# Causal attention, first stage: the exponentials' upper triangle zeroed by GpSimd in place of mask matmuls, results behind a step's four scores

## The chip, the cores and the metric

The kernel runs on one core of a Trainium2 chip. The metric is the device time of one execution in microseconds (us). Five engines work side by side, each in the order of its own queue: TensorE (PE), VectorE (DVE), ScalarE (ACT), GpSimd (POOL) and SyncE (SP, which only issues DMAs here). They are kept in step by semaphores that are waited on by hand.

## The reference

The input is x of 8 batches, 512 positions and 128 features. First comes causal attention with 16 heads of 8 features, a residual and a layernorm; then six layers of local attention and feed-forward, and a second layernorm. The change touches only the first attention:

```python
wei = jnp.einsum('bqhd,bkhd->bhqk', q, k) * C ** (-0.5)
causal = jnp.tril(jnp.ones((T, T), dtype=bool))
wei = jnp.where(causal, wei, -jnp.inf)
wei = jax.nn.softmax(wei, axis=-1)
out = jnp.einsum('bhqk,bkhd->bqhd', wei, v)
...
x = _layernorm(x + _L0_attn_ref(x, L0_attn_Wq, L0_attn_Wk, L0_attn_Wv), axis=-1)
```

## The kernel before

**Tiling.** The heads are taken in four groups g of four (`G1` = 4, `GH` = 4). Each of the four heads r of a group has 32 rows of the array. The 512 positions are four blocks of 128. A batch b is walked in 16 steps q, with group g = q // 4 and key block k = q % 4.

**Two passes.** The softmax needs each query's maximum first.

1. `scores(b, g, x)` multiplies queries (stationary) by keys for query block i = x // 2 and two heads, over (i + 1) x 128 keys, and adds the causal mask to the last block with a matmul of the bf16 identity by the mask (L951). VectorE's `maxima` (L656) reduces each pair. There are eight x in a group; scores x may run once maximum x-2 is done.
2. When a group has its eight maxima, VectorE negates them (`place`, L663), TensorE turns them (`turn_maxima`, L965), and VectorE adds them to the queries' spare row (`join`, L670). Then `shifted(b, q, r)` multiplies keys (stationary) by these queries: scores with the query's maximum already taken off, with keys on the partitions, for key block k and queries k x 128 to 512 (L976), so 512, 384, 256 and 128 columns for k = 0 to 3. A mask matmul follows on the first 128 columns (L978). Two PSUM banks, 4 and 5, take turns: product r waits for the exponential of product r-2. ScalarE's exponential (L489) writes to `p1[:, q % 2, r]` in SBUF; the trace calls it p_vwin.
3. `results1(b, q)` multiplies the values by the four exponentials of a step (L991, in the trace eight records) and accumulates over k in bank 6. After a group, ScalarE copies bank 6 (`copy_results`, L480); results of the next group's k = 0 wait for that copy. TensorE turns it (`turn_results`), and VectorE divides by the sums (`divide`, L678 and L680).

**Order on TensorE in `attend`.** The first pass of group g+1 is woven into the second pass of group g: at step q scores 2k, shifted 0 and 1, results of step q-1, scores 2k+1, shifted 2 and 3; at k = 1 the turned results of the group before, at q = 2 the turned norm of the batch before, at k = 3 the turned maxima. In the last group of a batch, projections of the next batch (`project`, L931) take the place of the scores; ScalarE's `high_part` (L460, L463) and VectorE's `low_part` (L640) split them into two halves of a float. Then all eight scores of the next batch's group 0 follow.

**Layernorm of the batch.** VectorE takes `statistics(b)` at the batch's end (up to L702, vv1), GpSimd raises vv1 to the power -0.5 (L381, rs1), and VectorE's `norm(b)` (L707, and a copy, L711) stands in its queue behind the maximum x=2 of the next batch's group 1. `turn_normed` and ScalarE's `to_stream` follow. In the first stage GpSimd does nothing else: a loop of eight waits and powers.

From 578 us on comes the stage of six layers, in which GpSimd's products and powers (L404, L412, L415) work; the change leaves it alone.

Of the kernel before, what the change touches and what calls it, by code (L numbers as in the profile page):

```python
# [23 lines left out]
ALU = mybir.AluOpType  # L24
# [4 lines left out]
BF16 = mybir.dt.bfloat16  # L29

P = 128
B, T, C = 8, 512, 128
# [7 lines left out]
GH = P // SLOT  # L40
MAXROW = 3 * D1
MAXES = 2 * NT
QUADS = G1 * NT
# [4 lines left out]
H, D, WIN = 16, 64, 32  # L48
# [20 lines left out]
def constants():  # L69

    f = np.float32
    half = np.arange(0, D, 2, dtype=f)
    inv_freq = f(1.0) / f(10000.0) ** (half / f(D))
    t = np.arange(T, dtype=f)
    freqs = t[:, None] * inv_freq[None, :]
    base = (half + f(0.4 * D)) / f(1.4 * D)
    power = (t - T // 2) / f(WIN // 2)
    scale = base[None, :] ** power[:, None]
    cos, sin = np.cos(freqs), np.sin(freqs)
    rows = np.zeros((T, 2, 2, D), f)  # L80
    for i, s in enumerate((scale * f(QK_SCALE), f(1.0) / scale)):
        rows[:, 0, i, :] = np.concatenate([cos * s, cos * s], -1)

        rows[:, 1, i, :] = np.concatenate([sin * s, -sin * s], -1)
    rot = rows.reshape(NT, P, 4 * D).transpose(1, 0, 2).reshape(P, NT * 4 * D)
    q = np.arange(P)[:, None] % WIN + WIN
    k = np.arange(2 * WIN)[None, :]
    mask = np.where((q < k) | (q > k + WIN), f(NEG), f(0.0))
    first = mask.copy()
    first[:WIN, :WIN] = NEG  # L90
    causal = np.where(np.arange(P)[:, None] < np.arange(P)[None, :], f(NEG), f(0.0))
    row = np.arange(P)[:, None] % SLOT // D1
    at_max = np.arange(P)[:, None] % SLOT == MAXROW
    slots = np.arange(P)[:, None] // SLOT == np.arange(P // SLOT)[None, :]
    parts = np.concatenate([-(row == 1).astype(f), at_max.astype(f) - (row == 2), at_max.astype(f), slots], 1).astype(f)
    return {
        "rot": np.ascontiguousarray(rot.astype(f)),
        "masks": np.ascontiguousarray(np.concatenate([mask, first, causal, causal.T], 1).astype(f)),
        "ident": np.eye(P, dtype=f),
        "parts": np.ascontiguousarray(parts),  # L100
    }
# [25 lines left out]
def build(nc, x, wq1_d, wk1_d, wv1_d, wqkv_d, qs_d, ks_d, wo_d, lng_d, lnb_d, w1_d, b1_d, w2_d, b2_d,  # L127
          rot_d, masks_d, ident_d, parts_d, out):
    with ExitStack() as ctx:
        def sb(name, shape, dt=F32):  # L130
            return ctx.enter_context(nc.sbuf_tensor(name, shape, dt))

        def sem(name):
            return ctx.enter_context(nc.semaphore(name))
# [4 lines left out]
        ident = sb("ident", [P, P])  # L139
        identb = sb("identb", [P, P], BF16)  # L140
        identh = sb("identh", [P, P], F16)
        masks = sb("masks", [P, 4 * WIN + 2 * P])
        maskb = sb("maskb", [P, 4 * WIN + 2 * P], BF16)
        ones = sb("ones", [P, P])
        mean_w = sb("mean_w", [P, P])
        center = sb("center", [P, P])
# [84 lines left out]
        v1_done, v1_copied = sem("v1_done"), sem("v1_copied")  # L231
        s1_done, mx1_done, neg1_done, mt1_done, qm1_done = (
            sem("s1_done"), sem("mx1_done"), sem("neg1_done"), sem("mt1_done"), sem("qm1_done"))
        st1_done, exp1_done, pv1_done, ot1_copied, on1_done, rl1_done, part1_done = (
            sem("st1_done"), sem("exp1_done"), sem("pv1_done"), sem("ot1_copied"), sem("on1_done"), sem("rl1_done"),
            sem("part1_done"))
        ln1_chain, stats1_done, rs1_done = sem("ln1_chain"), sem("stats1_done"), sem("rs1_done")
        back1_done, stream_in = sem("back1_done"), sem("stream_in")

# [126 lines left out]
        @block.gpsimd  # L366
        def _(pool):
            pool.memset(stream[:], 0.0).then_inc(zeroed, 1)
            pool.memset(kT[:], 0.0).then_inc(zeroed, 1)
            pool.memset(ones[:], 1.0).then_inc(zeroed, 1)  # L370
            pool.memset(mean_w[:], 1.0 / C).then_inc(zeroed, 1)
            pool.memset(neghalf[:], -0.5).then_inc(zeroed, 1)
            pool.memset(wq1, 0.0).then_inc(zeroed, 1)
            pool.memset(wk1, 0.0).then_inc(zeroed, 1)
            pool.memset(v1, 0.0).then_inc(zeroed, 1)
            pool.memset(mnat, 0.0).then_inc(zeroed, 1)
            pool.wait_ge(zeroed, 9)
            pool.memset(v1[:, :, :, D1:D1 + 1], 1.0).then_inc(zeroed, 1)
            with pool.Fori(0, B) as b:
                pool.wait_ge(ln1_chain, b * 5 + 3)  # L380
                pool.tensor_tensor(rs1[:], vv1[:], neghalf[:, 0:NT], ALU.pow).then_inc(rs1_done, 1)  # L381

            def make_table(l):
                pool.wait_ge(qks_in, l * 32 + 32)
                pool.wait_ge(consts_in, 16 * N_CONST)
                need(pool, cos_done, (l - 1) * PER_LAYER)
                need(pool, sin_done, (l - 1) * PER_LAYER)
                pool.tensor_tensor(tab[:, l % 2], rot[:], qks[:].unsqueeze(1).broadcast_to([P, NT * 2, 2 * D]),
                                   ALU.mult).then_inc(tab_done, 1)

            def step(n):
                l, b, it, u, hf, j = unit_of(n)
                for f, v in feeds(n):
                    if v == 5:
                        pool.wait_ge(fv_done, f + 1)
                        need(pool, bc_done, f)
                        pool.tensor_tensor(frs[:], fv[:], neghalf[:, 0:NT], ALU.pow).then_inc(frs_done, 1)
                if n >= N:
                    return

                pool.wait_ge(raw_done, n + 1)
                pool.wait_ge(tab_done, l + 1)
                need(pool, add_done, n)
                pool.tensor_tensor(qs_.rearrange("p (a h) d -> p a h d", a=2),  # L404
                                   raw.rearrange("p (a h) d -> p a h d", a=2),
                                   tab[:, l % 2, 2 * j + 1, :].rearrange("p (a o d) -> p a o d", a=2, o=1)
                                   .broadcast_to([P, 2, HH, D]),
                                   ALU.mult).then_inc(sin_done, 1)

                pool.wait_ge(red_done, n + 1)  # L410
                need(pool, rn_done, n)
                pool.tensor_scalar(cl[:], ss[:], 1e-24, None, ALU.max).then_inc(clamp_done, 1)  # L412
                pool.wait_ge(clamp_done, n + 1)
                need(pool, norm_done, n)
                pool.tensor_tensor(rn[:], cl[:], neghalf[:], ALU.pow).then_inc(rn_done, 1)  # L415
                if l + 1 < DEPTH and b == 1 and u == 6:
                    make_table(l + 1)

            make_table(0)
            pool.tensor_tensor(center[:], ident[:], mean_w[:], ALU.subtract).then_inc(center_ready, 1)  # L420
            pool.wait_ge(stream_in, 2 * B)
            pool.wait_ge(tab_done, 1)
            for k, part in enumerate((vB[0:64, :, 1], vB[64:128, :, 0], vA[0:64, :, 1], vA[64:128, :, 0], vA[:, 0])):
                need(pool, v_zeroed, k)
                pool.memset(part, 0.0).then_inc(v_zeroed, 1)
            pool.wait_ge(v_zeroed, 5)
            for n in range(N + LAG):
                step(n)
            with pool.Fori(0, B) as b:
                pool.wait_ge(fin_var, b + 1)  # L430
                pool.tensor_tensor(rs1[:], vv1[:], neghalf[:, 0:NT], ALU.pow).then_inc(fin_rs, 1)
# [474 lines left out]
        def _(pe):  # L906
# [62 lines left out]
            def shifted(b, q, r):  # L969

                g, k = q // NT, q % NT
                e = (b * QUADS + q) * GH + r
                need(pe, exp1_done, e - 1)
                if k == 0:
                    pe.wait_ge(qm1_done, b * G1 + g + 1)
                nc.tensor.matmul(banks[:, 4 + r % 2, 0:T - k * P], kz[:, g, r, k * P:(k + 1) * P],  # L976
                                 qm1[:, g % 2, k * P:T], start=True, stop=False)
                nc.tensor.matmul(banks[:, 4 + r % 2, 0:P], identb[:], maskb[:, 4 * WIN + P:4 * WIN + 2 * P],  # L978
                                 start=False, stop=True).then_inc(st1_done, 1)

            def results1(b, q):

                g, k = q // NT, q % NT
                n = b * QUADS + q
                pe.wait_ge(exp1_done, n * GH + GH)
                if k == 0:
                    need(pe, ot1_copied, b * G1 + g)
                if q == 0:
# [26 lines left out]
            def attend(b, more):  # L1015

                for q in range(QUADS):
# [8 lines left out]
                            project(b + 1, m)  # L1026
                    shifted(b, q, 0)
                    shifted(b, q, 1)
                    if q:
                        results1(b, q - 1)  # L1030
                    if g + 1 < G1:
                        scores(b, g + 1, 2 * k + 1)
                    if ahead:
# [1 line left out]
                            project(b + 1, m)  # L1035
                    shifted(b, q, 2)
                    shifted(b, q, 3)
                    if g and k == 1:
                        turn_results(b, g - 1, more)
                    if q == 2 and not (isinstance(b, int) and b == 0):  # L1040
# [250 lines left out]
```

## Time and profile before

| | us |
|---|---|
| median of three runs | 4066.41 |
| lowest and highest | 4061.07, 4066.44 |
| the profiled execution | 4065.69 |
| its span on the core | 4063.9 |
| first stage, up to the last power | 578 |

Busy share of the whole span: PE 94%, VectorE 87%, ScalarE 73%, GpSimd 58%. The mean granted clock of TensorE is 0.981 of full speed. The first stage looks otherwise: in it GpSimd works only at its beginning and eight times for 1 us.

How to read it: times are from the span's start. A row of the timeline gives start, busy time, engine, line, operation, output and inputs with their shapes, how many instructions are merged, and in brackets the idle time before with what ended it. Matmuls are pipelined, so their busy time overlaps; the distance between starts shows what one occupies. Full speed is 2.4 GHz, half is 1.2.

### The profile page before, as it was taken

To read this page: it belongs to the slowest core of one execution; us is meant where nothing else is said; L and a number is where in the kernel's file an instruction comes from. 1 tells how busy PE (TensorE), PEld (TensorE's weight loads), DVE (VectorE), ACT (ScalarE), POOL (GpSimd) and SP (SyncE) were. 2 spreads that over 40 slices of the span, in tenths; PEclk is the share of its full clock that TensorE was granted. 3 is DMA by queue.
4 is the path that set the end of the run, shared out by engine and by line. 5 is a ranking of instruction groups with operands and counts; after the bars stand their busy time and mean duration, and the time that the engine had idled before them with its cause. 6 is when DMAs were issued, how large, how long until landed. Compare 5 with 4: busy or idle time off the path is not lost.

```text
span 4063.9 us, 104655 instructions
## 1 busy us (share of the span) xinstructions
PE 3803.4 (94%) x39020; PEld 2328.5 (57%) x39020; DVE 3516.5 (87%) x4720; ACT 2949.0 (73%) x4841; POOL 2339.6 (58%) x1242
## 2 busy tenths in 40 slices
PE   7887868999999999999999999999999999999995
PEld 3444435666666666666666666666666666666663
DVE  5656658999999999999999999999999999999995
ACT  4444446878777787877778777877778787777873
POOL 1000026766666666667666666666676666666662
PEclk9889989999999999999999999999999999999997
DMA  2000002222232222222222222222222222222221
GB/s 66 3 5 3 3 12 57 59 59 61 59 82 62 59 59 60 74 72 58 60 60 60 80 64 59 61 58 69 77 59 59 60 59 76 68 60 60 60 59 34
DMA packets 282819, 224.92 MB, mean 55 GB/s; under 512 B 68342, under 2 KB 275828, under 8 KB 282356
## 3 DMA queue, kind: packets, MB, share of 16 engines
q1 hardware_dynamic: 282356, 218.70, 21.2%
q8 instruction: 297, 4.87, 0.5%
q14 instruction: 166, 1.36, 0.1%
HBM read 21.33 MB, written 2.10 MB: 6 GB/s over the span
## 4 chain that ended last, share of the span: by engine, by line
issue 42%; POOL 34%; DVE 14%; PE 5%; ACT 4%; POOLq 0%; DVEq 0%; ACTq 0%
POOL rn L415 17%; POOL heads_qk L404 15%; DVE heads_qk L794 3%; DVE heads_qk L801 3%; DVE mx L767 2%; POOL cl L412 2%; DVE lsum L820 1%; PE banks L1109 1%; DVE on L779 1%; PE banks L1157 1%; DVE qkr L813 1%; DVE fh L830 1%; ACT kT L585 1%; DVE sm L771 1%; ACT fg L599 1%
## 5 line engine op out<-in xcount | busy, mean ns | idle before, releaser
L404 POOL TENSOR_TENSOR heads_qk<-heads_qk,tab 128x1024 f32<-128x1024 f32 x384 | 1016.2, 2646 | 427.2 <-ACT heads_qk L526 427.0
L415 POOL TENSOR_TENSOR rn<-cl,neghalf 128x16 f32<-128x16 f32 x384 | 1127.4, 2936 | 32.0
L1086 PE MATMUL banks<-wqkv,stream 128*128 128x512 f32 x1536 | 727.7, 596 | 1.8 <-ACT stream L474 1.3
L549 ACT ACTIVATE pr<-sm 128x512 f32<-128x512 f32 x384 | 242.3, 631 | 441.3 <-DVE sm L771 440.8
L813 DVE TENSOR_TENSOR qkr<-heads_qk,rn 128x1024 f32<-128x1024 f32 x384 | 487.3, 1269 | 59.9 <-POOL rn L415 55.5
L526 ACT ACTIVATE heads_qk<-banks 128x1024 f32<-128x1024 f32 x384 | 393.3, 1024 | 195.6 <-PE banks L1086 191.1
L585 ACT ACTIVATE kT<-banks 64x512 f32<-64x512 f32 x768 | 451.6, 588 | 70.1 <-PE banks L908 60.1
L801 DVE TENSOR_TENSOR heads_qk<-heads_qk 128x1024 f32<-128x1024 f32 x384 | 470.4, 1225 | 15.4 <-POOL heads_qk L404 2.3
L785 DVE TENSOR_REDUCE ss<-heads_qk 128x16 f32<-128x1024 f32 x384 | 464.4, 1209 | 8.0 <-ACT heads_qk L531 8.0
L794 DVE TENSOR_TENSOR heads_qk<-heads_qk,tab 128x1024 f32<-128x1024 f32 x384 | 466.4, 1215 | 0.8 <-issue 0.8
L908 PEld LDWEIGHTS banks<-ident,qkr 128*128 128x128 f32 x3072 | 352.2, 141 | 187.2 <-issue 168.5
L1109 PEld LDWEIGHTS banks<-kT,qT 128*32 128x32 f32 x12288 | 312.0, 109 | 236.4 <-issue 221.4
L412 POOL TENSOR_SCALAR cl<-ss 128x16 f32<-128x16 f32 x384 | 98.4, 256 | 563.7 <-DVE ss L785 563.6
L908 PE MATMUL banks<-ident,qkr 128*128 128x128 f32 x3072 | 405.2, 275 | 16.0 <-DVE qkr L813 16.0
L1109 PE MATMUL banks<-kT,qT 128*32 128x128 f32 x12288 | 415.1, 276 | 4.2 <-ACT banks L565 0.3
L489 ACT ACTIVATE p_vwin<-banks 128x256 f32<-128x256 f32 (+3 forms) x512 | 199.8, 439 | 289.4 <-PE banks L978 287.1
L1121 PE MATMUL banks<-qv,pT 128*32 128x128 f32 x6144 | 403.3, 273 | 0.7 <-ACT pT L575 0.7
L1121 PE MATMUL banks<-p_vwin,pT 128*32 128x128 f32 x6144 | 403.2, 273 | 0.0
L767 DVE TENSOR_REDUCE mx<-banks 128x8 f32<-128x512 f32 x384 | 264.8, 690 | 153.0 <-PE banks L1109 150.1
L1164 PE MATMUL banks<-oT,wo 128*128 128x512 f32 x768 | 394.5, 606 | 0.0
L1092 PE MATMUL banks<-wqkv,stream 128*128 128x512 f32 x768 | 393.6, 594 | 0.0
L531 ACT ACTIVATE heads_qk<-banks 128x1024 f32<-128x1024 f32 x384 | 393.2, 1024 | 0.0
(135 smaller groups left out, 7047.8 us busy)
## 6 DMA issues: line engine op xcount, KB each, us to landing
p_vwin<-vn SPq DMA_DIRECT2D x1536, 64.0 KB, 2.1
qv<-vn SPq DMA_DIRECT2D x768, 64.0 KB, 2.1
qv<-vn SPq DMA_DIRECT2D x1344, 32.0 KB, 1.9
wqkv<-in_L_ffn_Wqkv_dram SPq DMA_DIRECT2D x12, 768.0 KB, 5.2
wo<-in_L_ffn_Wo_dram SPq DMA_DIRECT2D x6, 512.0 KB, 4.2
xin<-in_L_attn_x_dram SPq DMA_DIRECT2D x8, 256.0 KB, 2.8
w<-in_L_ffn_W_dram SPq DMA_DIRECT2D x6, 341.0 KB, 3.3
out_dram<-y SPq DMA_DIRECT2D x4, 256.0 KB, 2.3
```

The source lines that it names most:

```text
L404: pool.tensor_tensor(qs_.rearrange("p (a h) d -> p a h d", a=2), raw.rearrange("p (a h) d -> p a h d", a=2), tab[:, l % 2, 2 * j + 1, :].r ...
L415: pool.tensor_tensor(rn[:], cl[:], neghalf[:], ALU.pow).then_inc(rn_done, 1)
L585: nc.scalar.activation(kT[rows, :, r, PAD + mj * P:PAD + (mj + 1) * P], KB[rows, :].rearrange("p (h t) -> p h t", t=P), ACT.Copy).then_inc ...
L785: nc.vector.tensor_reduce(ss[:], sq, AX.X, ALU.add).then_inc(red_done, 1)
L794: nc.vector.tensor_tensor(qc.rearrange("p (a h) d -> p a h d", a=2), raw.rearrange("p (a h) d -> p a h d", a=2), tab[:, l % 2, 2 * j, :].r ...
L801: nc.vector.tensor_tensor(qc.rearrange("p h (t f) -> p h t f", t=2), qc.rearrange("p h (t f) -> p h t f", t=2), qs_.rearrange("p h (t f) - ...
L813: nc.vector.tensor_tensor(qkr[:], qc, rn[:].unsqueeze(2).broadcast_to([P, 2 * HH, D]), ALU.mult).then_inc(norm_done, 1)
L908: return nc.tensor.transpose(dst, src, ident[:])
L1086: last = nc.tensor.matmul(QK[:, i, :], stream[:, batch(b, at, P)], wqkv[:, i * INNER + hf * 512:i * INNER + hf * 512 + 512], start=True, s ...
L1109: last = nc.tensor.matmul(SB_[32 * w:32 * w + 32, h * P:(h + 1) * P].rearrange("p (r k) -> p r k", r=2), qT[:, h, 32 * w:32 * w + 32], kT[ ...
L1121: last = nc.tensor.matmul(OB[32 * w:32 * w + 32, h * P:(h + 1) * P].rearrange("p (r d) -> p r d", r=2), pT[:, h, 32 * w:32 * w + 32], v[:, ...
L1164: last = nc.tensor.matmul(FB, wo[:, c, :], oT[:, c, :], start=(c == 0), stop=(c == 7))
```

## The change

The transposed causal mask goes from the constants, and with it the mask matmul of each shifted product. In its place GpSimd zeroes the part of the exponentials that the mask had brought to zero: `cut` takes two heads at a time, the first 128 columns of each (keys on the partitions, queries along the columns), and keeps what has query >= key. There are two cuts in a step, 256 in all; the cut of a half waits for the second exponential of that half. Results wait for both cuts of their step. They also move: from between shifted 1 and scores 2k+1 of the next step to behind its shifted 3.

GpSimd's loop of powers becomes a written-out sequence: for each batch the cuts of its 16 steps, with the power of the batch before standing behind the cuts of step 1, and the last batch's power at the end.

```diff
-        "masks": np.ascontiguousarray(np.concatenate([mask, first, causal, causal.T], 1).astype(f)),
+        "masks": np.ascontiguousarray(np.concatenate([mask, first, causal], 1).astype(f)),
...
-            with pool.Fori(0, B) as b:
+            def power(b):
                 pool.wait_ge(ln1_chain, b * 5 + 3)
                 pool.tensor_tensor(rs1[:], vv1[:], neghalf[:, 0:NT], ALU.pow).then_inc(rs1_done, 1)
+
+            def cut(n, q, half):
+
+                pool.wait_ge(exp1_done, n * GH + 2 * half + 2)
+                diag = p1[:, q % 2, 2 * half:2 * half + 2, 0:P]
+                pool.affine_select(diag, diag, [[0, 2], [1, P]], ALU.is_ge, 0.0, base=0,
+                                   channel_multiplier=-1).then_inc(cut1_done, 1)
+
+            for b in range(B):
+                for q in range(QUADS):
+                    for half in range(2):
+                        cut(b * QUADS + q, q, half)
+                    if q == 1 and b:
+                        power(b - 1)
+            power(B - 1)
...
                 nc.tensor.matmul(banks[:, 4 + r % 2, 0:T - k * P], kz[:, g, r, k * P:(k + 1) * P],
-                                 qm1[:, g % 2, k * P:T], start=True, stop=False)
-                nc.tensor.matmul(banks[:, 4 + r % 2, 0:P], identb[:], maskb[:, 4 * WIN + P:4 * WIN + 2 * P],
-                                 start=False, stop=True).then_inc(st1_done, 1)
+                                 qm1[:, g % 2, k * P:T], start=True, stop=True).then_inc(st1_done, 1)
...
                 pe.wait_ge(exp1_done, n * GH + GH)
+                pe.wait_ge(cut1_done, 2 * n + 2)
...
                     shifted(b, q, 0)
                     shifted(b, q, 1)
-                    if q:
-                        results1(b, q - 1)
                     if g + 1 < G1:
                         scores(b, g + 1, 2 * k + 1)
...
                     shifted(b, q, 2)
                     shifted(b, q, 3)
+                    if q:
+                        results1(b, q - 1)
                     if g and k == 1:
                         turn_results(b, g - 1, more)
```

## Rows read from the trace of the kernel before

**Rows 1.** Windows: span, busy us of each engine, granted clock, DMA share, GB/s.
```profile
176.70:249.90 73.20, 60.95 (x448) 30.91 (x448) 43.32 (x87) 32.86 (x81) 1.01 (x1) 0.86 0.01 4
...
388.60:456.10 67.50, 53.84 (x448) 27.32 (x448) 43.14 (x88) 32.95 (x81) 1.01 (x1) 0.98 0.01 4
```

**Rows 2.** Groups of instructions by line, 0 to 640 us: the mask matmuls.
```profile
L978 PE MATMUL banks<-maskb,identb 128*128 128x128 bf16 x512 | 109.4, 229 | 0.0
```

**Rows 3.** Timeline, PE, 125 to 145 us, a middle group of a batch.
```profile
134.23 0.22 PE L978 MATMUL banks<-maskb,identb 128*128 128x128 bf16 x1
134.29 0.38 PE L976 MATMUL banks<-oT,heads_qk 128*128 128x512 f16 x1
...
137.44 1.06 PE L991 MATMUL banks<-p_vwin,qv 128*32 128x512 f32 x8 [0.19 <-ACT oT L480]
...
139.65 0.33 PE L949 MATMUL banks<-heads_qk,qv 128*128 128x384 f16 x1
...
143.04 0.64 PE L991 MATMUL banks<-p_vwin,qv 128*32 128x256 f32 x8
```

**Rows 4.** Timeline, ACT, the same group.
```profile
134.49 2.31 ACT L489 ACTIVATE p_vwin<-banks 128x512 f32<-128x512 f32 x4 [2.60 <-PE banks L978]
...
137.16 0.90 ACT L489 ACTIVATE p_vwin<-banks 128x384 f32<-128x384 f32 x2
```

**Rows 5.** Timeline, DVE, the same group, from join to join.
```profile
133.45 0.42 DVE L670 TENSOR_TENSOR oT<-banks,qv 128x512 f16<-128x512 f16 x1 [0.66 <-PE banks L965]
...
141.95 2.10 DVE L656 TENSOR_REDUCE mx<-banks 128x2 f32<-128x768 f32 x2 [0.21 <-PE banks L951]
144.37 1.22 DVE L656 TENSOR_REDUCE mx<-banks 128x2 f32<-128x1024 f32 x1 [0.32 <-PE banks L951]
...
146.49 0.42 DVE L670 TENSOR_TENSOR oT<-banks,qv 128x512 f16<-128x512 f16 x1 [0.66 <-PE banks L965]
```

**Rows 6.** Timeline, DVE: the joins around a group that is partly at half speed.
```profile
203.25 0.42 DVE L670 TENSOR_TENSOR oT<-banks,qv 128x512 f16<-128x512 f16 x1 [0.66 <-PE banks L965]
...
217.05 0.42 DVE L670 TENSOR_TENSOR oT<-banks,qv 128x512 f16<-128x512 f16 x1 [0.66 <-PE banks L965]
```

**Rows 7.** Timeline, PE: the first scores of the next batch.
```profile
164.95 0.23 PE L949 MATMUL banks<-heads_qk,qv 128*128 128x128 f16 x1 [1.13 <-DVE qv L640]
```

**Rows 8.** Groups of instructions by line, POOL, the whole span.
```profile
L404 POOL TENSOR_TENSOR heads_qk<-heads_qk,tab 128x1024 f32<-128x1024 f32 x384 | 1016.2, 2646 | 427.2 <-ACT heads_qk L526 427.0
...
L381 POOL TENSOR_TENSOR rs<-vv,neghalf 128x4 f32<-128x4 f32 x8 | 8.1, 1010 | 557.8 <-DVE vv L702 557.8
...
L373 POOL MEMSET oT<- 128x512 f32 x1 | 0.5, 524 | 0.0
...
L420 POOL TENSOR_TENSOR center<-ident,mean_w 128x128 f32<-128x128 f32 x1 | 0.5, 454 | 0.0
```

**Rows 9.** Timeline, PE: the last results of the last batch.
```profile
573.13 0.43 PE L991 MATMUL banks<-p_vwin,qv 128*32 128x128 f32 x8 [0.42 <-ACT p_vwin L489]
```

**Rows 10.** Timeline, all engines, the start of batch 3 at full speed.
```profile
250.20 1.02 POOL L381 TENSOR_TENSOR rs<-vv,neghalf 128x4 f32<-128x4 f32 x1 [72.23 <-DVE vv L702]
...
250.93 0.28 PE L949 MATMUL banks<-heads_qk,qv 128*128 128x256 f16 x1 [1.50 <-DVE mx L656]
...
251.69 0.87 ACT L489 ACTIVATE p_vwin<-banks 128x384 f32<-128x384 f32 x2 [1.43 <-PE banks L978]
...
252.08 1.11 DVE L707 TENSOR_SCALAR y<-y,mv,rs 128x128 f32<-128x128 f32 x4
...
253.69 1.55 DVE L656 TENSOR_REDUCE mx<-banks 128x2 f32<-128x512 f32 x2
...
258.94 1.23 DVE L656 TENSOR_REDUCE mx<-banks 128x2 f32<-128x1024 f32 x1 [0.22 <-PE banks L951]
```

**Rows 11.** Timeline, DVE, the start of batch 4, partly at half speed.
```profile
324.44 0.69 DVE L656 TENSOR_REDUCE mx<-banks 128x2 f32<-128x512 f32 x1 [1.06 <-PE banks L951]
...
330.04 1.23 DVE L656 TENSOR_REDUCE mx<-banks 128x2 f32<-128x1024 f32 x1 [0.22 <-PE banks L951]
```

More of the change, by code:

```diff
@@ L141, in build @@
         identh = sb("identh", [P, P], F16)
-        masks = sb("masks", [P, 4 * WIN + 2 * P])
-        maskb = sb("maskb", [P, 4 * WIN + 2 * P], BF16)
+        masks = sb("masks", [P, 4 * WIN + P])
+        maskb = sb("maskb", [P, 4 * WIN + P], BF16)
         ones = sb("ones", [P, P])
@@ L233, in build @@
             sem("s1_done"), sem("mx1_done"), sem("neg1_done"), sem("mt1_done"), sem("qm1_done"))
-        st1_done, exp1_done, pv1_done, ot1_copied, on1_done, rl1_done, part1_done = (
+        st1_done, exp1_done, pv1_done, ot1_copied, on1_done, rl1_done, part1_done, cut1_done = (
             sem("st1_done"), sem("exp1_done"), sem("pv1_done"), sem("ot1_copied"), sem("on1_done"), sem("rl1_done"),
-            sem("part1_done"))
+            sem("part1_done"), sem("cut1_done"))
         ln1_chain, stats1_done, rs1_done = sem("ln1_chain"), sem("stats1_done"), sem("rs1_done")
```

## The prediction

> **What bounds the kernel now.** I read the profile from the outside in. The page's part 5 and the windows by batch say where the change acts: the two GpSimd costs of the page (L404, L415) belong to the six-layer stage that starts at 578 us and isn't touched. The change lives in the first 578 us: eight batches of four groups of four steps. A full batch lasts 67.5 to 73.2 us, with TensorE's mean granted clock at 0.98 to 0.86 [rows 1]. The mask matmuls that go (L978) are 512, with 109 us busy [rows 2]. That number must not be taken as the gain: they are pipelined, and the next matmul starts 0.06 us behind a mask's start at 2.4 GHz [rows 3], so that all of them together occupy about 512 x 0.055 = 28 us, twice that per mask at 1.2 GHz. That is the ceiling. How much of it is on the path is read from a single group, laid out by engine in the timeline.
>
> A group in the middle of a batch at 2.4 GHz takes 13.04 us from one join (L670) to the next [rows 5]. Its path changes engine three times. First ScalarE: four exponentials without a pause, 134.49 to 136.80, the copy of the results, then two exponentials of the next step from 137.16 [rows 4]; TensorE's 512-column results wait for that copy until 137.44 [rows 3]. Then TensorE: results, scores, two shifted, the turned results, scores at 139.65 [rows 3]. Then VectorE: maxima and a divide with waits of 0.21 and 0.32 us only, the last maximum at 144.37, its negation, the turn, the join [rows 5]. While VectorE does the last maximum, TensorE has nothing on the path.
>
> **The change, part by part.**
> (a) *Masks out of the shifted scores, and results moved behind the fourth one, middle groups.* In the ScalarE part a mask costs only its 0.05 us ahead of the first exponential. Taking results away from between the second and third shifted product lets the third and fourth come as soon as a bank is free, but they then wait for the exponentials 0 and 1 of that step, which used to run beside results. In the 13.04 us group: exponential 1 ends at 138.06 as before, so the fourth shifted product starts at 138.12, results (of whose 1.06 us 1.0 pass before the next matmul can start) run 138.28 to 139.28, the turn 0.44, scores at 139.72: 0.07 later than the 139.65 of before [rows 3, 4]. Behind that, VectorE's 0.21 us wait before 141.95 goes, the 384-column results now stand ahead of the scores of 512 columns, which are ready for VectorE at 143.0, and the last maximum starts at 144.2 in place of 144.37 [rows 5]. The 256-column results (0.64 us from 143.04, 0.57 until the next start) leave the path: they fall beside the last maximum [rows 3]. Gain 0.17 to 0.24 us, taken as 0.2; VectorE's chain of maxima is late next. There are 17 such groups (two in each of eight batches, and the first of batch 0): -3.4 us.
> (b) *The same where the clock is at 1.2 GHz.* Such a group takes 13.80 us [rows 6]. Since the new order waits for ScalarE and VectorE there, most of the 0.76 us more is no longer needed. I count five such groups by the spacing of their matmuls; 0.55 us each above the 0.2: -2.8 us.
> (c) *Last group of a batch, with the next batch's projections.* TensorE bounds it. The masks give 14 x 0.055 = 0.8 us, but the first 128-column results (0.37 us) were hidden in a wait for the turned input and now aren't; the 512-column results and the turn come ahead of projection 4. The last 256-column results leave the path (0.57 us), so the last two exponentials and the two high parts behind them come some 0.6 us earlier, and with them the low parts that the next batch's scores wait for (TensorE starts them at 164.95 after 1.13 us of waiting for VectorE) [rows 7]. 0.55 us x 7 = -3.9 us. The maxima that follow are bound by VectorE alone and don't move.
> (d) *The cuts.* 256 new GpSimd instructions of 128x256 elements. GpSimd is idle here, and each cut but the last has one whole step before its results; what hides it is TensorE's two scores and four shifted products, over 1.7 us even in the shortest step. No row shows this operation. Bounds: a memset of 128x512 (0.52 us, so some 0.3 for half) that only writes; from above a two-input product, 0.454 us for 128 elements and 2.65 us for 1024 with the neighbours it has there, so some 0.75 for 256, and the 2.65 of the whole instruction as the far end [rows 8]. I take 0.6 us, nearer to the product, since a cut reads, compares and writes. Eight in a group are 4.8 us of 13: no bound. Without that cover each would cost 0.6 us before its results. It is bare once, at the last step of the last batch, where results already wait 0.42 us for the exponential [rows 9]; it costs 0.7 there, and ScalarE's pauses of that group, now without results in them, give about as much back: 0. Each results matmul also takes one wait more; at nothing to 0.04 us on three steps of a group that is 0 to 4 us, taken as 0.
>
> The Trainium skill's GPSIMD Engine Reference (Performance pitfalls for Q7 kernels) gives compare-and-select bodies 1.03 to 2.03 cycles per element; by that page's clock of 1.2 GHz it is an estimate of 0.2 to 0.4 us of body per cut, which would make the sum about 1 us smaller. No run so far shows it.
>
> (e) *The power behind the cuts.* This is the term that decides. The old loop runs GpSimd's power as soon as the variance is there: 250.20 to 251.22, ready 0.9 us before VectorE turns to the norm at 252.08 [rows 10]. In the changed order it stands behind both cuts of step 1 of the next batch. Step 1's scores can't begin before 250.93. Then, at 2.4 GHz: exponential 0 at 251.64, the fourth shifted product at 252.59, the last exponential ends at 253.42 (two took 0.87), cut to 254.1, power to 255.2 (1.01 us [rows 8]). VectorE is in order: behind its norm are the copy and the maximum x=3, which starts 1.61 us after the norm (252.08 to 253.69 [rows 10]), so now at 256.8. Scores x=5 wait for that maximum, and TensorE is in order too: two shifted products, 384-column results (0.79), the turned norm (0.4) and scores x=6 queue behind them, x=6 is ready at 260.3, and the last maximum starts at 261.5 in place of 258.94 [rows 10]. Loss 2.6 us. In four of the seven batch starts TensorE is at 1.2 GHz there (maximum x=3 waits 0.69 to 1.17 us for it; in the other three it waits for nothing), and before already had its maximum x=3 late (324.44) and the last one at 330.04 [rows 11]; worked in the same way (power done at 325.3, x=3 at 326.9, last maximum at 331.4) the loss is 1.35 us. 3 x 2.6 + 4 x 1.35 = +13.2 us. Batch 0 has no power, and the last batch's final power is where it was.
> (f) *The clock.* Batches with a mean granted clock of 0.86 and 0.98 took 73.2 and 67.5 us [rows 1], so clock costs 5.7 us per 0.12. (e) puts some 3 us of waiting into TensorE just behind a stretch in which it already waited for VectorE, and fewer matmuls run. Bounds: nothing (a gain is excluded, as nothing fills TensorE more), and 0.06 lower in each of seven batches, 20 us. I take one more short stretch at 1.2 GHz per batch at the 0.75 us that it costs a middle group (13.80 less 13.04 [rows 5, 6]): 7 x 0.75 = +5.2 us.
>
> What speaks against this change in the Trainium skill is the page TensorE: Matmul & The Clock Gate (What's actually happening): activity is what releases the half clock, so that waits and removed matmuls can cost more than they save. By that rule the sum goes to the upper end of (f). The rows agree in sign, as the batch with the lowest granted clock is the longest [rows 1].
>
> **Sum.** -3.4 - 2.8 - 3.9 + 13.2 + 5.2 = +8.3 us. The profiled execution took 4065.69 us (span 4063.9 and 1.8 around it), 0.7 below the median of 4066.41, and inside the three runs. 4065.7 + 8.3 = 4074.
>
> **Rivals.**
> *Faster: the power's place costs little.* If VectorE made up for the late norm (x=4 to x=7 had 0.95, 0.36 and 0.22 us of waits in their stretch, 1.5 in all), (e) would be 1.1 x 7 = 8 at 2.4 GHz, nearer nothing at 1.2, so +3, and with no clock loss and middle groups all at 0.75 less the result is -12.8 - 3.9 + 3 = -14: 4052. For it: VectorE is busy 43 of a batch's 67.5 us [rows 1]. Against: both in-order queues, and the 0.79 and 0.4 us of TensorE work that now come behind the wait. 0.16.
> *Slower by the clock.* (f) at 20 and (e) at 2.6 x 7 = 18, less 10 of gains: +28, 4094. For: the batch of 73.2 us. Against: the new order leans less on TensorE. It decides from about 0.04 of mean clock. 0.24.
> *GpSimd becomes the bound.* If a cut takes over 13.04 / 8 = 1.6 us, eight no longer fit in a group. At the far bound of 2.65 us they are 21.2 us, 8 us more in some 31 groups: +250, 4315. Against: per element that is four times what the product takes. 0.07. (The page GPSIMD Engine Reference, Elementwise, puts data-dependent branching at about 12 cycles per element; by that a cut would be an estimate of 2.6 us, this rival. No row shows whether it applies.)
> That the change doesn't do what it says is no rival for the masks, as the matmuls are gone from the program.
>
> **Chances and range.** My forecast, a small loss around 4074, has 0.53, and its own range is 4060 to 4086. About 0.2%, 8 us, is what a measurement of this kernel can tell from no change. The forecast lies at that bound: 0.34 of its 0.53 within, 0.17 above, 0.02 below. Faster: 0.14 of the first rival and 0.02, 0.16; same: 0.34 + 0.02, 0.36; slower: 0.17 + 0.24 + 0.07, 0.48. The range takes in the forecast, most of the clock rival and part of the faster one: 4054 to 4102.
>
> **What would show it.** Right: the power starts some 4 us after the variance in batches 1 to 7 and VectorE waits for it before the norm, about 3 us each; the middle groups' joins stand 12.8 us apart; cuts of 0.6 us that results never wait for but at the end; mean granted clock of a batch 0.01 to 0.03 lower. Wrong: cuts over 1.6 us and results waiting for GpSimd; batches under 67 us; joins 12 us apart, which would mean that TensorE, not ScalarE and VectorE, was the bound of a group.

## The result and the profile after

The changed kernel takes 4080.78 us (median of 7 runs, 4072.48 to 4086.38), the kernel before 4065.44 in the same comparisons (7 runs). The ratio is 1.0044, with a 95% interval of 1.0034 to 1.0054: slower by 14 to 22 us. The profiled execution took 4086.38 us, the slowest of its seven and 20.7 more than the 4065.69 of before.

Of the 66 executions of the kernel before that stand beside the experiments below, 35 took 4053 to 4062 us at a mean granted clock of 0.982 to 0.985 and 31 took 4063 to 4073 us at 0.978 to 0.981 (the profiled one, 4065.69 us at 0.981, is of the second kind), so that its medians shift by a few us with the mixture.

The first stage holds 19.6 of the 20.7 us: its last variance (L702 before, L717 after) stands at 577.8 us before and at 597.4 after. The windows by batch (span, busy us of each engine, granted clock, DMA) answer to [rows 1]:

```profile
182.90:254.60 71.70, 56.42 (x384) 25.78 (x384) 43.24 (x88) 32.99 (x81) 14.37 (x33) 0.90 0.01 4
...
324.30:396.20 71.90, 57.13 (x384) 26.27 (x384) 43.20 (x88) 32.90 (x81) 14.37 (x33) 0.88 0.01 4
```

TensorE has 64 instructions fewer in a batch. Its mean granted clock in batches 1 to 6 is 0.85, 0.90, 0.94, 0.88, 0.91 and 0.85, where before had 0.94, 0.86, 0.91, 0.94, 0.98 and 0.94. The groups of instructions of the first 660 us show the new wait, and the price of a cut that could only be bounded from [rows 8]:

```profile
L387 POOL TENSOR_SCALAR_AFFINE_SELECT p_vwin<-p_vwin 128x256 f32<-128x256 f32 x256 | 106.9, 418 | 465.6 <-ACT p_vwin L504 465.6
...
L1005 PEld LDWEIGHTS banks<-p_vwin,qv 128*32 128x32 f32 x1024 | 21.7, 113 | 27.5 <-issue 18.6 <-POOL p_vwin L387 2.2 <-ACT p_vwin L504 0.8
...
L722 DVE TENSOR_SCALAR y<-y,mv,rs 128x128 f32<-128x128 f32 x32 | 11.5, 421 | 22.4 <-POOL rs L381 22.4
```

A cut takes 0.418 us. Results hardly wait for one (2.2 us in 128 steps). VectorE's norm, which before waited for the power only once (1.1 us, at the stage's end), now waits 22.4 us for it: the same 1.1 at the end and 3.0 in each of batches 1 to 7.

The start of batch 4 answers to [rows 11]. First GpSimd's timeline: the power stands behind the second cut of step 1.

```profile
328.68 0.41 POOL L387 TENSOR_SCALAR_AFFINE_SELECT p_vwin<-p_vwin 128x256 f32<-128x256 f32 x1 [0.87 <-ACT p_vwin L504]
329.05 1.01 POOL L381 TENSOR_TENSOR rs<-vv,neghalf 128x4 f32<-128x4 f32 x1
```

VectorE's timeline there: 3.26 us of waiting, then the norm, its copy and the queued maxima, and later 2.60 us of waiting for TensorE.

```profile
330.10 1.12 DVE L722 TENSOR_SCALAR y<-y,mv,rs 128x128 f32<-128x128 f32 x4 [3.26 <-POOL rs L381]
...
336.81 2.36 DVE L671 TENSOR_REDUCE mx<-banks 128x2 f32<-128x1024 f32 x2 [2.60 <-PE banks L966]
```

TensorE's timeline tells where those 2.60 us come from: after its wait of 2.00 us most of the work that queued behind it runs at 1.2 GHz (384-column results 1.51 us, 0.85 at full speed; the turned norm 1.12, 0.61 at full speed).

```profile
332.46 0.34 PE L964 MATMUL banks<-heads_qk,qv 128*128 128x384 f16 x1 [2.00 <-DVE mx L671]
...
333.57 1.51 PE L1005 MATMUL banks<-p_vwin,qv 128*32 128x384 f32 x8
335.01 1.12 PE L923 MATMUL banks<-ident,y 128*128 128x128 f32 x4
```

The joins of a batch's middle groups answer to [rows 5] and [rows 6]; this is VectorE's timeline of batch 1.

```profile
124.89 0.42 DVE L685 TENSOR_TENSOR oT<-banks,qv 128x512 f16<-128x512 f16 x1 [0.66 <-PE banks L980]
...
131.77 0.96 DVE L671 TENSOR_REDUCE mx<-banks 128x2 f32<-128x768 f32 x1 [2.19 <-PE banks L966]
...
134.35 2.35 DVE L671 TENSOR_REDUCE mx<-banks 128x2 f32<-128x1024 f32 x2 [0.26 <-PE banks L966]
...
137.59 0.42 DVE L685 TENSOR_TENSOR oT<-banks,qv 128x512 f16<-128x512 f16 x1 [0.66 <-PE banks L980]
...
145.35 0.96 DVE L671 TENSOR_REDUCE mx<-banks 128x2 f32<-128x768 f32 x1 [2.16 <-PE banks L966]
...
151.18 0.42 DVE L685 TENSOR_TENSOR oT<-banks,qv 128x512 f16<-128x512 f16 x1 [0.66 <-PE banks L980]
```

The first of them takes 12.70 us (13.04 before), the second 13.59. In the first the maximum x=4 comes 6.88 us after the join, against 6.84 before, as worked out; the last two maxima then run without a pause. The second holds a stretch at 1.2 GHz, from 138.9 to 141.6 (granted clock 0.50); its maximum x=4 comes 7.76 us after the join, and these 0.88 us are the whole difference between the two groups.

Cutting the first stage at the joins gives this account for every kernel below, in us of its one profiled execution. "Starts" are the seven stretches from join 0 to join 1 of batches 1 to 7, "second" and "third" the seven groups that follow each, "last" the seven last groups with the next batch's projections and first scores, "end" the rest from the last join to the last variance. The rest (everything up to join 3 of batch 0) is 75 to 80. "Clock" is the mean granted clock of the first stage.

| kernel | clock | starts | second | third | last | end | stage | ratio to before, 95% interval |
|---|---|---|---|---|---|---|---|---|
| before | 0.93 | 109.1 | 92.8 | 94.0 | 189.9 | 14.6 | 577.8 | 1 |
| changed | 0.89 | 129.4 | 88.8 | 93.1 | 191.3 | 16.6 | 597.4 | 1.0044 (1.0034 to 1.0054) |
| e1 power at step 0 | 0.89 | 109.5 | 90.5 | 94.0 | 191.8 | 16.6 | 579.3 | 0.9999 (0.999 to 1.0008) |
| e2 late power alone | 0.94 | 131.2 | 91.2 | 93.1 | 187.0 | 15.4 | 596.1 | 1.005 (1.0037 to 1.0062) |
| e3 results moved alone | 0.95 | 108.1 | 90.8 | 90.8 | 189.3 | 15.1 | 572.5 | 0.9993 (0.9984 to 1.0002) |
| e4 e1, results back | 0.91 | 105.4 | 93.0 | 98.4 | 186.6 | 18.0 | 581.5 | 1.0016 (1.0005 to 1.0026) |
| e5 e1, warmed | 0.96 | 107.2 | 88.3 | 88.3 | 187.9 | 15.5 | 562.1 | 0.9973 (0.9962 to 0.9984) |
| e6 e1, masks kept | 0.95 | 109.3 | 90.8 | 90.8 | 186.8 | 15.8 | 570.3 | 0.9989 (0.9979 to 0.9999) |
| e7 e1, warmed more | 0.99 | 100.6 | 88.3 | 88.4 | 182.2 | 14.8 | 549.4 | 0.9935 (0.992 to 0.9951) |
| e8 before, warmed | 0.98 | 109.5 | 90.6 | 90.6 | 186.3 | 14.6 | 568.3 | 0.9972 (0.9962 to 0.9982) |
| e9 before, warmed more | 0.99 | 101.7 | 90.6 | 90.6 | 186.3 | 14.6 | 561.2 | 0.9962 (0.9948 to 0.9976) |
| e10 e7 again | 0.99 | 100.5 | 88.2 | 88.4 | 182.2 | 16.7 | 551.0 | 0.9939 (0.9924 to 0.9955) |

### The profile page after: what moved, and what is told of

The parts are those of the page before. It is cut to its first block, busy times and chain, and to the rows that moved or that the text cites. A ratio compares the mean times of both kernels' runs of the same rounds, so it can differ in the third digit from the quotient of the medians.

```text
span 4084.7 us, 103968 instructions
## 1 busy us (share of the span) xinstructions
PE 3808.8 (93%) x38508; PEld 2310.2 (57%) x38508; DVE 3516.0 (86%) x4720; ACT 2950.1 (72%) x4841; POOL 2448.6 (60%) x1498
## 4 chain that ended last, share of the span: by engine, by line
POOL 35%; issue 31%; DVE 18%; PE 11%; ACT 5%; POOLq 0%; DVEq 0%; ACTq 0%
POOL rn L430 17%; POOL heads_qk L419 16%; DVE heads_qk L816 3%; DVE heads_qk L809 3%; DVE mx L782 2%; DVE mx L671 2%; PE banks L991 2%; POOL cl L427 2%; PE banks L1005 1%; DVE lsum L835 1%; PE banks L946 1%; DVE on L794 1%; PE banks L1123 1%; PE banks L964 1%; PE banks L1171 1%
## 5 line engine op out<-in xcount | busy, mean ns | idle before, releaser
L816 DVE TENSOR_TENSOR heads_qk<-heads_qk 128x1024 f32<-128x1024 f32 x384 | 470.4, 1225 | 15.4 <-POOL heads_qk L419 2.3
L923 PEld LDWEIGHTS banks<-ident,qkr 128*128 128x128 f32 x3072 | 352.6, 141 | 187.9 <-issue 168.8
```

The lines of the kernel that those rows point to most:

```text
L816: nc.vector.tensor_tensor(qc.rearrange("p h (t f) -> p h t f", t=2), qc.rearrange("p h (t f) -> p h t f", t=2), qs_.rearrange("p h (t f) - ...
L923: return nc.tensor.transpose(dst, src, ident[:])
```

## Experiments

**e1: the power one step earlier.**

```diff
-                    if q == 1 and b:
+                    if q == 0 and b:
                         power(b - 1)
```

> The changed kernel with the power one step earlier, behind the cuts of step 0 of the next batch. Theory A (the power's place is what costs): the 22.4 us that VectorE waits for the power before the norm go; the seven batch starts (join of group 0 to join of group 1), 129.4 us together in the changed kernel, come back to about 109 or a little under, and the time is about 4062, 3 us under before. Theory B (the removed matmuls and the waits lower the clock everywhere, and that costs): only some 5 to 8 us come back, about 4074, and the starts stay above 120 us.

Measured: 4062.91 us, ratio 0.9999. The starts fall from 129.4 to 109.5 us. GpSimd's timeline in batch 1: the power ends at 109.5, and the norm starts at 110.13 without a wait.

```profile
108.52 1.01 POOL L381 TENSOR_TENSOR rs<-vv,neghalf 128x4 f32<-128x4 f32 x1
```

One instruction's place in GpSimd's queue is worth 18.1 of the stage's 19.6 us, and the total can't be told from before (interval 0.999 to 1.0008). B is refuted as the cause of the loss, but the clock stays at 0.89.

**e2: the late power in the kernel before.**

```diff
-            with pool.Fori(0, B) as b:
-                pool.wait_ge(ln1_chain, b * 5 + 3)
-                pool.tensor_tensor(rs1[:], vv1[:], neghalf[:, 0:NT], ALU.pow).then_inc(rs1_done, 1)
+            for b in range(1, B):
+                pool.wait_ge(exp1_done, (b * QUADS + 1) * GH + 4)
+                power(b - 1)
+            power(B - 1)
```

> The kernel before with its power alone made late: it waits for the last exponential of step 1 of the next batch; masks, results and everything else as before, no cuts. A: the same loss without any cut, 13 to 20 us, about 4082, with VectorE waiting 2 to 3 us for the power in each of seven batches. B: at most 7 us, about 4070.

Measured: 4082.0 us, ratio 1.005. Without a cut, without a mask less, the starts take 131.2 us, 22.1 more than before. VectorE waits 35.2 us for the power, 4.9 in each of batches 1 to 7, which is more than the 2 to 3 expected; the loss is the expected one. Groups of instructions:

```profile
L712 DVE TENSOR_SCALAR y<-y,mv,rs 128x128 f32<-128x128 f32 x32 | 11.1, 409 | 35.2 <-POOL rs L381 35.2
```

So taking the delay out of the changed kernel gives back its loss, and putting it into the old one makes it.

**e3: results moved alone**, masks and prompt power as before.

```diff
                     shifted(b, q, 1)
-                    if q:
-                        results1(b, q - 1)
...
                     shifted(b, q, 3)
+                    if q:
+                        results1(b, q - 1)
```

> The kernel before with its results moved behind the fourth shifted product, masks kept, no cuts, power as before. A: the move by itself gives most of the small gain of a group at full speed (0.2 to 0.3 us in 24 groups, 5 us), less half-speed stretches that now come or go: 4060 to 4066. B: since no matmul is removed, the clock stays at 0.98 and the gain is 6 to 10 us, 4057.

Measured: 4057.59 us, ratio 0.9993. A group at full speed takes 12.98 us in place of 13.04: the move alone brings 0.06, against A's 0.2 to 0.3. It leaves no stretch at half speed in the second and third groups but one, of batch 0. B's total, 4057, came in, but its gain of 6 to 10 us isn't shown: the interval (0.9984 to 1.0002) takes in no change. VectorE's timeline, a middle group of batch 1:

```profile
121.77 0.42 DVE L670 TENSOR_TENSOR oT<-banks,qv 128x512 f16<-128x512 f16 x1 [0.66 <-PE banks L965]
...
128.82 0.96 DVE L656 TENSOR_REDUCE mx<-banks 128x2 f32<-128x768 f32 x1 [2.14 <-PE banks L951]
...
131.50 2.35 DVE L656 TENSOR_REDUCE mx<-banks 128x2 f32<-128x1024 f32 x2 [0.38 <-PE banks L951]
```

The maximum x=4 comes 7.05 us behind the join, 0.21 later than before. From there to the next join it takes 5.93 us in place of 6.20, as the last two maxima run without a pause.

**e4: cuts, but results where they were**, with e1's power.

```diff
                     shifted(b, q, 1)
+                    if q:
+                        results1(b, q - 1)
...
                     shifted(b, q, 3)
-                    if q:
-                        results1(b, q - 1)
```

> As e1_power_step0, but with results where they were, between shifted 1 and the scores behind it: the cuts without the move. A cut ends about 0.5 us behind its exponential, and the second shifted product of the next step waits for the same exponential, so results would wait some 0.3 us for GpSimd in most steps. Theory A (the move is there to hide the cut): groups at full speed take 13.1 to 13.5 us in place of 12.70, total 4066 to 4074. Rival: the cuts hide anyway and the total is that of e1, 4063.

Measured: 4070.37 us, ratio 1.0016. Groups of instructions, the results' weights: 25.1 us of waits for GpSimd, where the changed kernel has 2.2.

```profile
L1005 PEld LDWEIGHTS banks<-p_vwin,qv 128*32 128x32 f32 x1024 | 22.1, 112 | 49.4 <-POOL p_vwin L387 25.1 <-issue 19.6 <-ACT p_vwin L504 4.7
```

Middle groups of batches 1 to 7 take 13.1 to 14.7 us. The move is what hides the cuts; by itself it is worth little.

**e6: e1 with the masks kept beside the cuts.** The masks bring to zero what the cut then zeroes again.

```diff
-                                 qm1[:, g % 2, k * P:T], start=True, stop=True).then_inc(st1_done, 1)
+                                 qm1[:, g % 2, k * P:T], start=True, stop=False)
+                nc.tensor.matmul(banks[:, 4 + r % 2, 0:P], identb[:], maskb[:, 4 * WIN + P:4 * WIN + 2 * P],
+                                 start=False, stop=True).then_inc(st1_done, 1)
```

> As e1_power_step0, but with the 512 mask matmuls kept ahead of the exponentials, and the cuts too: only the matmuls come back. Clock theory: the removal of the masks is what lets the third group and the last one fall to half speed, so with them the groups take 13.0 us throughout, the last ones 26.7, and the total is that of e3_results_moved, 4058, faster than e1 although more is computed. Rival (it is the order and the waits, not the masks, that drop the clock): half-speed groups of 13.6 us and more remain and the total is 4066 to 4070.

Measured: 4060.83 us, ratio 0.9989. Middle groups at 12.9 to 13.0 us throughout, last groups at 26.72 (one of 26.49). The windows of the first stage, this one and e1:

```profile
0.00:570.30 570.30, 455.24 (x3583) 224.84 (x3583) 345.26 (x691) 266.36 (x649) 126.14 (x277) 0.95 0.05 14
```

```profile
0.00:579.30 579.30, 459.83 (x3071) 211.19 (x3071) 344.07 (x691) 266.86 (x649) 126.91 (x277) 0.89 0.05 14
```

512 matmuls more, and the stage is 9.0 us shorter. The intervals of the two totals just overlap, and e1's profiled execution (4066.28) lies at the top of its runs, so the size is open. That the clock comes back with the masks is not: over the whole execution it is 0.974 to 0.978 in all twelve runs of e1 and 0.982 to 0.984 in all twelve of e6. In the profiles e1 has eight middle groups of 13.5 to 13.6 us among batches 1 to 7, e6 none, although TensorE's longest waits between 45 and 560 us are about 2.0 us in both. The starts, where e6 still has its half-speed stretches, are alike (109.3 and 109.5).

**e5 and e8: needless matmuls in TensorE's waits**, in e1 and in the kernel before. They write to bank 7, which the turn of the maxima overwrites.

```diff
+                for i in range(20 if g == 0 else 10):
+                    nc.tensor.matmul(FB[:, 0:P], identb[:], maskb[:, 4 * WIN:4 * WIN + P], start=True, stop=True)
                 pe.wait_ge(neg1_done, b * G1 + g + 1)
```

> As e1_power_step0, with 10 needless matmuls of 128 columns (20 for group 0) ahead of each turn of the maxima, where TensorE waits for VectorE; they write to a bank that the turn overwrites. B: the waits are what drops the clock, so the stretches at half speed in the third group and in the last group go (13.6 to 12.7 us and 28.3 to 26.3 us) and the time falls by some 10 to 15 us below e1. A: within 3 us of e1, as VectorE and ScalarE bound a group.

> The kernel before with the needless matmuls of e5_warm (10 ahead of each turn of the maxima, 20 for group 0). If waits alone decide the clock, the few stretches at half speed of before (groups of 13.8, one last group of 29.4, starts of 16.4) go and it gains 5 to 8 us, to 4052; the difference between it and e5 is then what masks and move are worth at an equal clock, 24 x 0.35 + 7 x 0.4, some 8 us less what the starts give. Rival: the gain of e5 is of the change alone, and this one stays at 4058.

Measured: e5 4050.29 us, ratio 0.9973; e8 4054.18, ratio 0.9972. In e5's timeline of VectorE the middle groups of batches 1 to 6 take 12.62 or 12.63 us, where the changed kernel had 12.70 and 13.59.

B's mechanism holds, though it wasn't the loss: work without a use, put where TensorE waits, buys 12.6 us over e1 by the medians, as expected. Four of e5's seven last groups stay at 27.5 us, and three of e8's starts at 16.2. It does as much for the kernel before, so e8's rival falls. Whether the change is worth something at this clock stays open here: e5 and e8 have the same ratio to before, but they were timed at different times, and their stages are 562.1 and 568.3 us.

**e7, e9 and e10: more of them**, and both kernels at an equal clock. e7 and e10 add them to e5, e9 to e8; `warm(n)` issues n of the matmuls above.

```diff
-                for i in range(20 if g == 0 else 10):
+                for i in range(30 if g == 0 else 10):
...
                     shifted(b, q, 1)
+                    if ahead and k == 0:
+                        warm(14)
...
+                    if q == 0 and not (isinstance(b, int) and b == 0):
+                        warm(20)
                     if g and k == 1:
                         turn_results(b, g - 1, more)
```

> As e5_warm, with needless matmuls in three more waits of TensorE: 30 in place of 20 ahead of the first turn of a batch, 14 while the turned input is copied, 20 behind step 0's scores. Clock theory: the last groups at 27.5 us come to 26.1 and the starts at 15.5 to 14.5, so 5 to 10 us below e5, about 4042. Rival: no more to be had, as the added matmuls end later than the waits that they fill: 4050 or above.

> The kernel before with all the needless matmuls of e7_warm_more, at the same places; masks, results and power as before. If the clock is then full in both, its groups stay at 12.96 us against 12.62 and its last groups at 26.64 against 26.06, so it should be some 0.34 x 24 + 0.58 x 7 = 12 us above e7_warm_more: 4050. Rival: the change has no worth at an equal clock, and the two agree within 3 us.

> The same kernel as e7_warm_more once more, timed beside e9 on one chip: 0.6 to 0.7% under before, about 12 us under e9.

Measured: e7 4039.18 us (0.9935); beside each other on one chip e9 4048.9 (4045.05 to 4049.52) and e10 4039.45 (4034.87 to 4041.65). The windows of their first stage:

```profile
0.00:561.20 561.20, 474.86 (x4301) 261.42 (x4301) 343.93 (x691) 265.08 (x649) 19.64 (x21) 0.99 0.05 15
```

```profile
0.00:551.00 551.00, 462.77 (x3789) 238.38 (x3789) 344.24 (x690) 264.73 (x649) 128.28 (x277) 0.99 0.05 15
```

At a clock of 0.99 in both, masks out and results moved are worth 9.5 us by the medians, where 12 were expected. By the profiles it is 10.2 us of the first stage, of which 1.0 lies ahead of the first join (39.3 and 38.3 us), where no shifted product or result has run yet. Middle groups differ by 12.96 - 12.62 = 0.34 us, last groups by 26.64 - 26.06 = 0.58. e7 and e10, one kernel, are the fastest of all: 0.6% under the kernel before.

## Why the prediction held, and where it was off

The forecast was 4074 (+8.3 us) with slower as the likeliest sign; measured are +18 by the ratio, +20.7 in the profiled execution. The sign and what decides it, the power's place, were right, but the sum is less than half of the loss. That 4080.78 lies inside the range is owed to its width: the measured loss stands about halfway between the forecast and the clock rival (+28). Of the 11.5 us that the terms below miss together, 5.3 are those of the last groups. The terms against the join account (after less before):

- **(e) with the clock, starts.** Forecast 13.2 and, of (f), 5.2; measured 129.4 - 109.1 = +20.3, so the two together were 1.9 short. That the power's place decides is shown by e1 and e2. In batch 3, worked out at full speed, the loss is 17.09 - 14.72 = 2.4 us against 2.6. Mis-sized is the 1.35 us for the starts at half speed: in batch 4 it is 19.35 - 16.51 = 2.8. I had let the clock be full again behind the power; the timeline shows the 384-column results and the turned norm at 1.2 GHz there. The mechanism was right; (f) had 0.75 a batch for such a stretch, and that was too little.
- **(a) middle groups at full speed.** Forecast -0.2 each, measured 13.04 to 12.70, -0.34. e3 tells that the move alone is 0.06 of it, so the masks give most. What I had worked out, the later scores and the last maxima without a pause, is the move. The masks' 0.28 is what I had mis-sized (I gave them 0.05): with them gone the maximum x=4 comes 6.88 us behind the join in place of e3's 7.05, and VectorE waits 0.26 in place of 0.38 ahead of x=6.
- **(b) middle groups at half speed.** This step failed. I argued that ScalarE and VectorE would cover most of the 0.76 us; such a group now takes 13.58, 0.88 above a full-speed one, and all of that is lost ahead of the maximum x=4: up to there VectorE waits 5.23 us for TensorE's scores, 4.36 in the full-speed group. All seventeen middle groups together: -4.2 (88.8 + 93.1 and 39.4 of batch 0, less 92.8 + 94.0 and 38.7) against -6.2, as seven of them are at half speed, where before had five.
- **(c) last groups.** Forecast -3.9, measured +1.4: the largest miss. Where the clock is full the term was right in kind: 26.33 against 26.72, -0.39 against -0.55. But four of seven now take 27.5 to 28.3 us, where before had one over 27 (29.39). The term had no room for a lower clock in these groups.
- **(d) cuts.** 0.418 us against 0.6, and never the bound, so the third rival falls. The rule on compare-and-select in the Trainium skill's GPSIMD Engine Reference (Performance pitfalls for Q7 kernels), by which the body of a cut is an estimate of 0.2 to 0.4 us, fits the 0.418 of the whole instruction. The rule for data-dependent branching in the same page of the Trainium skill (Elementwise), by which a cut would be an estimate of 2.6 us, is not what this trace shows. The end, forecast at 0, costs 2.0: its first results run at half speed (1.93 us, 1.06 at full speed), and the last ones wait for the last cut:

```profile
585.98 1.93 PE L1005 MATMUL banks<-p_vwin,qv 128*32 128x512 f32 x8
...
592.73 0.43 PE L1005 MATMUL banks<-p_vwin,qv 128*32 128x128 f32 x8 [0.37 <-POOL p_vwin L387]
```

- **(f) clock.** Forecast a mean 0.01 to 0.03 lower; measured 0.93 to 0.89. I placed the added half-speed stretches behind the power. They are in the third, the last and the end groups too. e1 keeps them (0.89) without any late power, while e6, with the masks back (0.95), loses those of the third and last groups. The page TensorE: Matmul & The Clock Gate (What's actually happening) of the Trainium skill, which I weighed as the rule against this change, says that activity is what releases the half clock. The runs agree: without the masks the stage's clock is lower (0.89 in e1, 0.95 in e6), and added matmuls raise it (0.96 in e5, 0.99 in e7).
- The faster rival fell: VectorE did not make up for the late norm. The clock rival (+28) was to decide from about 0.04 of mean clock. The stage's clock did fall by 0.04, but the loss came to 21 at most.

Sum of the account: starts 20.3, middle groups -4.2, last ones 1.4, end 2.0, first join 0.3; 19.8, which is the 19.6 us between 577.8 and 597.4 but for rounding. It rests on one profiled execution of each kernel.

## What to carry to other kernels

When an idle engine gets new work, the price is rarely that work; it is what already stood in its queue and was prompt. Follow each old instruction of that engine to who waits for it, and put it ahead of the new ones at its ready time. And before matmuls are taken out of a stage in which TensorE also waits, look at its granted clock: here removal and move together were worth 9.5 us after the waits had been filled (e10 against e9), and nothing that can be told from zero before (e1).

## What was not expected

Needless matmuls in TensorE's waits make the kernel faster: 94 of 128 columns in a batch (50 in e5) took the first stage's mean granted clock from 0.89 to 0.99 and 0.6% off the whole time, and adding 512 masks to a kernel that doesn't need them shortened its stage by 9.0 us in the profile, while the medians differ by 2 us only (e6 and e1, timed at different times). In the main stage, where TensorE is hardly idle, nothing of this was tried.
